# A second accumulating DMA of three lanes instead of six, and a deeper fold on VectorE

### Which function is being tuned?

```python
def _cin_layer(x0, xk, W, b):              # W2: (128, 128, 39)
    out = jnp.einsum('bhd,bmd,shm->bsd', xk, x0, W) + b[None, :, None]
    return jax.nn.relu(out)
x1 = _cin_layer(x0, x0, W1, b1)
x2 = _cin_layer(x0, x1, W2, b2)
p1 = x1.sum(axis=-1)
p2 = x2.sum(axis=-1)                       # sum over the 16 dimensions d
```

### What does the change do?

The second accumulating DMA of a slab adds lanes 0 to 2 onto lanes 9 to 11. VectorE folds the 11 lanes 3 to 13: in place from 11 to 6 (5 lanes added onto 5), then 6 to 3 into `folded`, for each dimension, and then for the four dimensions together lane 1 and lane 2 of `folded` onto lane 0. The folds stand at other places, from one slab after the first DMA of their dimension, and the pair products for layer 1 are moved around them. ScalarE's wait for the first DMA stands before its fourth group of a slab, the first that writes `scaled`.

```diff
--- before.py
+++ after.py
@@ -53,20 +53,21 @@
 D_TERMS = sum(len(GROUP_OF[g]) for g in D_GROUPS)
 D_UPTO = {g: sum(len(GROUP_OF[x]) for x in D_GROUPS if x <= g) for g in D_GROUPS}
 HALF = NA // 2 * GROUP * S2
-QUARTER = HALF // 2
+MORE = 3 * S2
 D_LANES = 2
 LANES = HALF // S2 + D_LANES
-FOLD_LANES = QUARTER // S2 + D_LANES
-FOLDS = QDIMS + 3
+LEVELS = 2
+FOLDS = LEVELS * QDIMS + 3
 FIELDS_AT = (2, 3)
 TURN_AT = (2, 9)
 KEEP_AT = (3, 0)
-PAIRS_AT = {(2, 6): (2, 0), (2, 9): (2, 1), (3, 1): (2, 2), (3, 3): (2, 3),
+PAIRS_AT = {(1, 9): (2, 0), (3, 1): (2, 1), (3, 3): (2, 2), (3, 9): (2, 3),
             (0, 1): (1, 4), (0, 3): (1, 5)}
-USE_AT = {(3, 0): (2, 0), (3, 3): (2, 1), (3, 6): (2, 2), (3, 9): (2, 3),
+USE_AT = {(3, 0): (2, 0), (3, 5): (2, 1), (3, 8): (2, 2), (0, 2): (1, 3),
           (0, 5): (1, 4), (0, 9): (1, 5), (1, 2): (1, CHUNKS)}
 REST_AT = {(0, 9): (2, 0)}
 REST_HIGH_AT = {(2, 2): (2, 0)}
@@ -82,7 +83,8 @@
 FIRST_X1_AT = (2, 2)
 X1_AT = (1, 4)
 SPLIT_AT = (2, 1)
-FOLD_AT = {(0, 6): 1, (1, 6): 2, (2, 6): 3, (2, 9): QDIMS, (3, 1): QDIMS + 1, (3, 3): QDIMS + 2, (3, 6): 0}
+FOLD_AT = {(0, 6): [4], (0, 9): [5], (1, 3): [6], (1, 6): [7], (1, 9): [8], (2, 1): [9], (2, 3): [10],
+           (2, 6): [0], (2, 9): [1], (3, 6): [2], (3, 9): [3]}
 P1_AT = (1, 9)
 P2_AT = (3, 9)
 AHEAD = 3
@@ -171,7 +173,7 @@
         x1_low = sb("x1_low", [P, 2, QCOLS], f32r)
         scaled = sb("scaled", [P, 2, HALF])
         lanes = sb("lanes", [P, QDIMS, LANES * S2])
-        folded = sb("folded", [P, QDIMS, FOLD_LANES // 2 * S2])
+        folded = sb("folded", [P, QDIMS, 3 * S2])
         relu_sum = sb("relu_sum", [P, QDIMS, S2])
         p1_part = sb("p1_part", [P, QUARTERS, P])
         p1_t = sb("p1_t", [P, BATCH])
@@ -268,8 +270,8 @@
         terms_added = sem("terms_added")
         halves_added = [sem(f"halves_added_{d}") for d in range(QDIMS)]
         halves_begun = sem("halves_begun")
-        quarters_begun = sem("quarters_begun")
-        quarters_added = [sem(f"quarters_added_{d}") for d in range(QDIMS)]
+        more_begun = sem("more_begun")
+        more_added = [sem(f"more_added_{d}") for d in range(QDIMS)]
         fold_step = sem("fold_step")
         p2_made = sem("p2_made")
         p2_turned = sem("p2_turned")
@@ -431,12 +433,12 @@
                 nc.gpsimd.dma_start(lanes[:, d, 0:HALF], scaled[:, d % 2, :],
                                     accum_op=ALU.add).then_inc(halves_added[d], 16)
-            def add_quarters(t, q, d):
+            def add_more(t, q, d):
                 pool.wait_ge(halves_added[d], t * (16 * QUARTERS) + 16 * (q + 1))
-                pool.sem_inc(quarters_begun)
-                nc.gpsimd.dma_start(lanes[:, d, QUARTER:HALF], lanes[:, d, 0:QUARTER],
-                                    accum_op=ALU.add).then_inc(quarters_added[d], 16)
+                pool.sem_inc(more_begun)
+                nc.gpsimd.dma_start(lanes[:, d, HALF - MORE:HALF], lanes[:, d, 0:MORE],
+                                    accum_op=ALU.add).then_inc(more_added[d], 16)
             def tile(t, first=False, last=False):
                 for q in range(QUARTERS):
@@ -450,11 +452,11 @@
                             pool.wait_ge(fields_copied, (t + 2) * 2)
                         add_halves(t, q, d)
                         if d:
-                            add_quarters(t, q, d - 1)
+                            add_more(t, q, d - 1)
                         elif q:
-                            add_quarters(t, q - 1, QDIMS - 1)
+                            add_more(t, q - 1, QDIMS - 1)
                         elif not first:
-                            add_quarters(t - 1, QUARTERS - 1, QDIMS - 1)
+                            add_more(t - 1, QUARTERS - 1, QDIMS - 1)
                         if i < LAST_SLAB and not last:
                             for f in range(FIRST_TABLES + LAST_TABLES * i // LAST_SLAB,
@@ -469,7 +471,7 @@
             with pool.Fori(1, TILES - 1) as t:
                 tile(t)
             tile(TILES - 1, last=True)
-            add_quarters(TILES - 1, QUARTERS - 1, QDIMS - 1)
+            add_more(TILES - 1, QUARTERS - 1, QDIMS - 1)
             pool.wait_ge(gathered, TILES * 16 * FIELDS + 16 * FIRST_TABLES)
@@ -556,12 +558,12 @@
                         n = t * SLABS + i
                         if not (first and q == 0):
-                            act.wait_ge(fold_step, t * (FOLDS * QUARTERS) + (FOLDS * (q - 1) + d + 1))
-                        if not (first and i < 2):
-                            b = (d - 2) % QDIMS
-                            act.wait_ge(halves_added[b], t * (16 * QUARTERS) + 16 * (q if d < 2 else q + 1))
+                            act.wait_ge(fold_step, t * (FOLDS * QUARTERS) + (FOLDS * (q - 1) + LEVELS * (d + 1)))
                         for a, g in enumerate(A_GROUPS):
+                            if a == NA // 2 and not (first and i < 2):
+                                b = (d - 2) % QDIMS
+                                act.wait_ge(halves_added[b], t * (16 * QUARTERS) + 16 * (q if d < 2 else q + 1))
                             act.wait_ge(parts_made, n * GROUPS + (g + 1))
                             for j, m in enumerate(GROUP_OF[g]):
                                 lane = GROUP * a + j
@@ -699,17 +701,23 @@
             def fold(step, t, q):
                 base = t * (FOLDS * QUARTERS) + FOLDS * q
-                if step < QDIMS:
-                    dve.wait_ge(quarters_added[step], t * (16 * QUARTERS) + 16 * (q + 1))
-                    dve.wait_ge(terms_added, (t * SLABS + QDIMS * q + step) * D_TERMS + D_TERMS)
-                    middle = QUARTER + FOLD_LANES // 2 * S2
-                    nc.vector.tensor_tensor(out=folded[:, step, :], in0=lanes[:, step, QUARTER:middle],
-                                            in1=lanes[:, step, middle:LANES * S2], op=ALU.add).then_inc(fold_step, 1)
-                elif step < QDIMS + 2:
-                    n = 2 * S2 if step == QDIMS else S2
+                if step < LEVELS * QDIMS:
+                    d, level = divmod(step, LEVELS)
+                    if level == 0:
+                        dve.wait_ge(more_added[d], t * (16 * QUARTERS) + 16 * (q + 1))
+                        dve.wait_ge(terms_added, (t * SLABS + QDIMS * q + d) * D_TERMS + D_TERMS)
+                        nc.vector.tensor_tensor(out=lanes[:, d, 4 * S2:9 * S2], in0=lanes[:, d, 4 * S2:9 * S2],
+                                                in1=lanes[:, d, 9 * S2:14 * S2], op=ALU.add).then_inc(fold_step, 1)
+                    else:
+                        dve.wait_ge(fold_step, base + step)
+                        nc.vector.tensor_tensor(out=folded[:, d, :], in0=lanes[:, d, 3 * S2:6 * S2],
+                                                in1=lanes[:, d, 6 * S2:9 * S2], op=ALU.add).then_inc(fold_step, 1)
+                elif step < LEVELS * QDIMS + 2:
+                    lane = step - LEVELS * QDIMS + 1
                     dve.wait_ge(fold_step, base + step)
-                    nc.vector.tensor_tensor(out=folded[:, :, 0:n], in0=folded[:, :, 0:n], in1=folded[:, :, n:2 * n],
+                    nc.vector.tensor_tensor(out=folded[:, :, 0:S2], in0=folded[:, :, 0:S2],
+                                            in1=folded[:, :, S2 * lane:S2 * (lane + 1)],
                                             op=ALU.add).then_inc(fold_step, 1)
                 else:
                     dve.wait_ge(fold_step, base + step)
@@ -837,11 +845,11 @@
                             if last and (q, d, g) in TOP_LOW_AT:
                                 make_top_low(*TOP_LOW_AT[q, d, g])
                             if (d, g) in FOLD_AT:
-                                step = FOLD_AT[d, g]
-                                if step == 0:
-                                    fold(0, t, q)
-                                elif not (first and q == 0):
-                                    fold(step, *((t, q - 1) if q else (t - 1, QUARTERS - 1)))
+                                for step in FOLD_AT[d, g]:
+                                    if step < 2 * LEVELS:
+                                        fold(step, t, q)
+                                    elif not (first and q == 0):
+                                        fold(step, *((t, q - 1) if q else (t - 1, QUARTERS - 1)))
                             if (d, g) == P2_AT and q == 0 and not first:
                                 keep_p2(t - 1)
@@ -851,7 +859,7 @@
             tile(TILES - 1, last=True)
             keep_p2_low(0)
             keep_p2_low(1)
-            for step in range(1, FOLDS):
+            for step in range(LEVELS * 2, FOLDS):
                 fold(step, TILES - 1, QUARTERS - 1)
             keep_p2(TILES - 1)
             make_top_low("wt2", 0)
```

### What does the profiler show before the change?

The page is one execution under the profiler, slowest core; times in us unless marked ns, Lnnn a source line. Parts: engine busy times, 40 slices in busy tenths (PEclk is TensorE's granted clock), DMA queues, the critical chain, the costliest instruction groups (busy, mean ns, idle before and its releaser), DMA issues.

```text
span 2511.6 us, 43920 instructions
## 1 busy us (share of the span) xinstructions
PE 2252.1 (90%) x9008; PEld 1665.5 (66%) x9008; DVE 1836.2 (73%) x5046; ACT 1820.9 (73%) x6479; POOL 1243.9 (50%) x1185
## 2 busy tenths in 40 slices
PE   0699998989899898998989899898989989899999
PEld 0377776767667676776767677676767767677766
DVE  1478877868778776876778688686878868688872
ACT  0478776868678686877777688676768777787884
POOL 7545454545546454554545455454554555455120
PEclk9999999999999998999999999999999999999999
DMA  2589997989989798898989889798998989899980
GB/s 83 122 191 205 205 199 161 205 183 190 204 176 204 170 205 182 182 205 178 197 182 201 188 180 209 168 199 179 201 203 177 204 170 203 183 196 203 202 164 2
DMA packets 178576, 455.92 MB, mean 182 GB/s; under 512 B 34137, under 2 KB 45313, under 8 KB 177457
## 3 DMA queue, kind: packets, MB, share of 16 engines
q0 software_dynamic: 94528, 307.39, 65.5%
q1 hardware_dynamic: 83738, 146.32, 19.0%
q10 hardware_dynamic: 72, 0.14, 0.0%
HBM read 124.88 MB, written 8.66 MB: 53 GB/s over the span
## 4 chain that ended last, share of the span: by engine, by line
PE 51%; DMA 16%; ACT 12%; issue 10%; DVE 4%; SPq 4%; POOL 3%; ACTq 0%; DVEq 0%; POOLq 0%
PE parts L926 13%; PE parts L927 12%; PE parts L928 12%; DMA lanes<-scaled 11%; PE x_sum L890 10%; ACT scaled L570 6%; ACT lanes L570 4%; POOL rows L403 2%; DMA rows<-tbl,idx 2%; DMA rest_other<-fields_t 2%; SPq L328 2%; DVE lanes L811 2%; SPq L329 1%; ACT x_full L503 1%; PE parts L957 1%
## 5 line engine op out<-in xcount | busy, mean ns | idle before, releaser
L926 PE MATMUL parts<-w_high,x_high 128*128 128x512 f32 (+1 forms) x2560 | 1180.7, 461 | 157.1 <-ACT lanes L570 131.5
L570 ACT ACTIVATE lanes<-parts,act_fields 128x128 f32<-128x128 f32 x3072 | 861.5, 390 | 353.1 <-DMA lanes<-scaled 169.2
L811 DVE SCALAR_TENSOR_TENSOR lanes<-parts,dve_fields,lanes 128x128 f32<-128x128 f32 x3328 | 941.0, 340 | 202.2 <-PE parts L928 194.7
L927 PE MATMUL parts<-w_low,x_high 128*128 128x512 f32 (+1 forms) x2560 | 999.3, 390 | 0.0
L928 PE MATMUL parts<-w_high,x_low 128*128 128x512 f32 (+1 forms) x2560 | 997.9, 390 | 0.0
L570 ACT ACTIVATE scaled<-parts,act_fields 128x128 f32<-128x128 f32 x3072 | 839.1, 419 | 85.9 <-PE parts L928 85.6
L403 POOL DMA_INDIRECT rows<-tbl,idx x650 | 758.4, 1167 | 198.7 <-issue 197.4
L926 PEld LDWEIGHTS parts<-w_high,x_high 128*128 128x128 f32 x2560 | 487.8, 191 | 400.9 <-ACT lanes L570 159.3
L431 POOL DMA_DIRECT2D lanes<-scaled x256 | 247.7, 968 | 854.4 <-ACT scaled L570 745.1
L927 PEld LDWEIGHTS parts<-w_low,x_high 128*128 128x128 f32 x2560 | 489.2, 191 | 173.9 <-issue 94.6
L928 PEld LDWEIGHTS parts<-w_high,x_low 128*128 128x128 f32 x2560 | 487.0, 190 | 100.7
(11 more groups left out here) (98 smaller groups left out, 794.0 us busy)
## 6 DMA issues: line engine op xcount, KB each, us to landing
lanes<-scaled POOLq DMA_DIRECT2D x256, 768.0 KB, 9.1
lanes<-lanes POOLq DMA_DIRECT2D x256, 384.0 KB, 9.9
other<-spread_from SPq DMA_DIRECT2D x384, 234.0 KB
one<-spread_from SPq DMA_DIRECT2D x64, 234.0 KB
rows<-tbl,idx POOLq DMA_INDIRECT x650
spread_from<-fields_t SPq DMA_DIRECT2D x64, 132.0 KB
other<-spread_from SPq DMA_DIRECT2D x64, 88.0 KB
rest<-rest SPq DMA_DIRECT2D x63, 68.0 KB
```

Source lines behind the costliest of these rows:

```text
L570: last_one = nc.scalar.activation(into, parts[:, g % BANKS, S2 * j:S2 * (j + 1)], ACT.Copy, scale=act_fields[:, m, i:i + 1])
L811: nc.vector.scalar_tensor_tensor(out=into, in0=part, scalar=scale, in1=into if made else b2_rows[:], op0=ALU.mult, op1=ALU.add).then_inc(t ...
L926: nc.tensor.matmul(into, high, w2_high[:, w], start=True, stop=False)
L927: nc.tensor.matmul(into, high, w2_low[:, w], start=False, stop=False)
```

### What were the times without the change?

| | before |
|---|---|
| median of 3 runs | 2517.46 us (2508.09 to 2517.99) |
| the profiled execution's own time | 2513.65 us |
| its span | 2511.6 us |
| mean granted TensorE clock | 0.967 |
| TensorE matmul busy | 2252.1 us (90%) |
| VectorE busy | 1836.2 us (73%) |
| ScalarE busy | 1820.9 us (73%) |
| GpSimd busy | 1243.9 us (50%) |
| queue q0 (issued by GpSimd) | 307.39 MB, 65.5% of 16 engines' span |
| queue q1 | 146.32 MB, 19.0% |

### Faster or slower?

Run time went up by 16.1%.

| | before | after |
|---|---|---|
| median | 2514.9 us (4 runs) | 2917.43 us (4 runs, 2914.89 to 2925.02) |
| the profiled execution's span | 2511.6 us | 2914.9 us |
| mean granted TensorE clock | 0.967 | 0.929 |
| TensorE busy | 2252.1 us | 2398.8 us |
| VectorE busy | 1836.2 us | 1948.2 us |

The changed kernel takes 1.161 times as long (95% interval 1.1576 to 1.1644), some 400 us more. Every engine is busy for a smaller share of the span. First the view of waits of the changed kernel, which answers to the earlier trace rows: who waited, for how many us in total, how often, and the longest.

The account below looks back on a forecast made before the run. The prediction took a ring of 256 slabs, about 9.2 us each, through TensorE, ScalarE, VectorE and the accumulating DMA to bound the time. It summed 2517 - 100 + 20 + 32 to about 2470 us, range 2395 to 2570.

Parts of the forecast that it names:

- the term for the early folds: VectorE's folds asked for one slab sooner: waits of 2 to 4 us at first, mostly hidden, charged 32 us.
- the strongest case on the other side: Early folds hold VectorE until its banks stop TensorE 2.5 us every quarter, 160 us: 2597 us at worst, 2560 if half hidden.
- the tightest: Place of the fourth dimension's fold, where the banks hide least: charged 0.5 us for each of 64 quarters, 32 us.
- ScalarE's wait for the first DMA, moved half a slab later: Wait over 4 us later should all but vanish; some 100 of TensorE's 131.5 us on ScalarE's lane writes come back.
- The added work of VectorE: Fold adds grow 0.55 us a slab, 140 us in all; mostly fits in VectorE's idle time, charged 20 us.
- the sum: All charged terms on the kernel's time: 2517 - 100 + 20 + 32 = about 2470 us.
- The landing of the second DMA: Time from the second DMA's issue to landing: 9.9 us before, perhaps 8 after the change.

### Why was the prediction wrong?

**The main cause.** The change moved VectorE's first fold of each dimension one slab earlier (that of the fourth dimension three groups more), and VectorE reaches the new places of the second and fourth dimensions before the second accumulating DMA has landed. VectorE waited 540 us there (8.9 us before). With the folds one slab later and all else of the change kept, the kernel took 2354 us instead of 2917; with only the early places put into the kernel before, it took 3044 us instead of 2511. So the early places are needed for the loss and are enough for it: 563 us lie between the two kernels that differ in them alone. That this is near the 540 us that VectorE waited is no rule: with only the early places put into the kernel before, VectorE waited 849 us and the time rose by 533 us.

**The step that failed** was the term for the early folds. The prediction had read the wait nearly right: VectorE at the place 4.3 us after the DMA's issue, a landing after some 8 us, a hold of 2 to 4 us. It then said that VectorE would wait so "at first, and then run late by that much", that the five banks would hide most of it, and charged 0.5 us a quarter, 32 us. The holds came again in every quarter: 5.0 us at the fourth dimension and 3.3 us at the second, 8.4 us a quarter (540 / 64). Even the strongest case on the other side charged only 2.5 us a quarter, and so ended at 2597 us, 320 us short. VectorE did not stay late by a constant. The waits say how this closes into a ring: TensorE stops for the bank, ScalarE gets its parts later (it waited 665 us for TensorE, 160 us before), finishes the slab later and so lets the next DMAs be issued later (GpSimd waited 1310 us for ScalarE, 745 us before), and the next fold meets a landing that has moved with it. No run broke one link of this ring alone, so the order of events is read from the waits and not shown by an experiment. One stop was seen whole: 4.31 us of VectorE's waiting, then 2.77 us of TensorE's.

**What the banks hide is the time to the next needed bank, not half a slab.** The fourth dimension's fold stands at `(1, 3)`, behind group 3 of the second slab of the next quarter, and the hold comes in front of group 6, whose bank TensorE needs for the second group of the next slab. That place was named the tightest, rightly, but priced far too low: with the fourth dimension's two folds put later, and the steps shared by the four dimensions with them, the kernel took 2602 us, 315 us less. The second dimension's fold was not priced apart at all.

**Pair products** were left out. The change puts one of them behind the second dimension's fold in VectorE's order, and TensorE waited 184 us for pair products instead of 27 us, 174 us of it behind that fold. This way the hold reaches TensorE past the five banks, whatever they hide. With the folds late the wait was 20 us; with the early places in the kernel before, whose pair products stand elsewhere, it was 36 us. The changed kernel with its pair products alone put back was not run, so what their places cost is not known apart from the folds.

**The clock** was left out too. Busy time of TensorE grew by 147 us at the same instructions (2252 to 2399), and with late folds it was 2214 us at a granted clock of 0.993. Behind a stop of 2.77 us the granted clock was 0.50 for over 2.6 us, which is the 1.2 GHz level, and 7 matmuls were started where 12 are at 2.4 GHz. The Trainium skill, "TensorE: Matmul & The Clock Gate", Part 1, says that the throttled state is the default and that activity releases it. The trace agrees in that the lower clock follows an idle stretch; it came only after TensorE had been busy again for over a microsecond. So a part of the 400 us was lost after the waits, in matmuls that ran slower; it was not measured apart from them. An estimate from the mean granted clocks: 7.1% of 2915 us is 207 us of full speed lost, against 3.3% of 2512 us, 83 us, before.

**What was right.** ScalarE's wait for the first DMA, moved half a slab later: 100 us expected, 95.5 us measured with the folds late. The way over TensorE's wait for ScalarE's lanes was as said (97.1 us with the wait at its old place, 16.7 us with it moved). The 169 us that ScalarE sat on the first DMA were not what was gained: with the lighter second DMA and the folds late it was 10.3 us even with the wait at its old place, and the gain came with 75 us less idle time at the first instruction of a tile, 13 times, which the prediction does not have. So the price of this term was in part luck. In the slow kernel the moved wait was worth nearly nothing (2917 us with it, 2927 us without), where ScalarE waited 640 to 665 us for TensorE either way. The added work of VectorE: 140 us expected, 141 us measured. It was charged at 20 us; the lighter DMA, the deeper fold and the moved pairs gained 61 us together, which the sum did not expect, and how this splits between them was not tried. The landing of the second DMA: 8 us expected, 7.8 us measured. The gains were there, about 157 us of them against the 80 us of the sum; the places of the folds turned them into a loss of some 400.

**The smaller transfer.** Half of the bytes shortened the landing by only a fifth: 9.9 to 7.8 us by the change, 9.5 to 7.8 us between the two kernels with early folds. In the Trainium skill, "DMA: Bandwidth & Descriptors", section "Anatomy of one DMA", a fixed part of about 2.0 us is followed by bytes over 436,000 a us; an estimate by it is 2.9 us for the 384 KB and 2.5 us for the 192 KB. The trace agrees that bytes are the smaller part, and disagrees on the size: the landings were some three times as long, and the measured ones decide. The 768 KB transfer is issued 0.6 us ahead on the same queue, and the DMA engines were 95% busy with this and other traffic in the 6.3 us behind the issue that was looked at.

### What carries over to other kernels?

When a consumer in a fixed program order is moved, compare two times from the trace before anything else: when the engine will reach the new place after the producer's issue, and how long the producer takes to land. If the first is shorter, expect to pay at every turn of the loop, as the second and fourth dimensions did here, unless the next engine's buffers outlast both the hold and the work behind it. Being "late by a constant" can be assumed only where nothing feeds back into the next issue. Look at everything that stands behind the moved wait: banks were one way to TensorE here, and a pair product was the other. Making a transfer smaller does not buy an earlier deadline in proportion: here half the bytes bought 2 us, and the deadline was moved by a whole slab, about 9 us.

### What did the runs show of the hardware?

Landing times of one accumulating transfer: 384 KB took 9.9 and 9.5 us, 192 KB took 7.8 to 8.8 us in five kernels that differ in what goes on around it. So both the bytes and the traffic about it count, and half of the bytes saved about a fifth.

A mean DMA share hides a full DMA stage. In the slow kernel the sixteen engines were busy for 66% of the span (139 GB/s, against 182 GB/s before), but over the 6.5 us behind each issue of the second DMA they were busy for 89% on average, counted from the packets of the trace, and for 95% in the window shown. So the low mean does not say that the transfer had bandwidth to spare; in the window shown the engines stood empty behind the landing, where the next issue waited for ScalarE.

After one 2.77 us stop TensorE was busy again for over a microsecond before the granted clock fell to the 1.2 GHz level, and it stood at 0.50 for at least 2.6 us while TensorE was busy all the time: the price of a stop was partly paid behind it.
